# A graph network kernel: a rewritten node stage, transposes in fours behind each first layer, both row copies on VectorE

## The diff under test

The second bank of turned rows is copied by VectorE too; ScalarE has no copy left. The eight transposes of a step are split in four and four, each four behind one half's first layer, each bank with semaphores of its own. `value` and `gate` get four buffers instead of two. Nodes are numbered j * 128 + p instead of p * 98 + j, and the search takes 4 columns at a time in 25 rounds instead of 3 in 34. The first layer norm of the nodes moves from the node stage into the edge stage, between its steps (`node_mean`, `node_base`), with one square root for all nodes. The node stage has no loops: GpSimd issues all 98 gathers first, into one tile for all nodes, and then the 98 scatters; the row that crosses the middle of the edge list is mended in SBUF and no longer through HBM; the receiver's table `r_proj` is not stored any more. The float32 copy of `keep` is made at the start of `attention`. `finish` is unrolled and gathers by `R["end"]` directly.

```diff
-Q = 3
-NC = 102
+Q = 4
+NC = 100
...
-            def turn_rows(c, m):
+            def turn_rows(c, m, k):
 
                 pe.wait_ge(scanned, c + 1)
-                wait(pe, rows_ready, c * 2)
+                wait(pe, rows_ready[k], c)
                 cols = sums[m][:, :].rearrange("p (e j) -> p j e", j=J)
-                for j in range(J):
-                    last = nc.tensor.transpose(tr_ps[:, j // 4, (j % 4) * P:(j % 4 + 1) * P], cols[:, j, :], R["ident"][:, :])
-                last.then_inc(turned, 1)
+                for j in range(4):
+                    last = nc.tensor.transpose(tr_ps[:, k, j * P:(j + 1) * P], cols[:, 4 * k + j, :], R["ident"][:, :])
+                last.then_inc(turned[k], 1)
...
                     layer2(c, u)
                     if not last:
                         layer1(c + 1, (m + 1) % 4, u, round + (m + 1) // 4)
-                if not first:
-                    turn_rows(c - 2, (m + 2) % 4)
+                    if not first:
+                        turn_rows(c - 2, (m + 2) % 4, u)
 
             pe.wait_ge(weights_in, 16 * WEIGHTS)
...
-            def outs(c, b, u):
+            def outs(c, m, u):
                 n, half = c * 2 + u, slice(u * HB, u * HB + HB)
                 act.wait_ge(v_ready, n + 1)
                 if u == 0:
-                    wait(act, msg_ready, c - 1)
-                nc.scalar.activation(value[b][:, half], v_ps[:, :], ACT.Silu, bias=b2[:, :]).then_inc(gated, 1)
+                    wait(act, msg_ready, c - 3)
+                nc.scalar.activation(value[m][:, half], v_ps[:, :], ACT.Silu, bias=b2[:, :]).then_inc(gated, 1)
 
                 act.wait_ge(g_ready, n + 1)
-                nc.scalar.activation(gate[b][:, half], g_ps[:, :], ACT.Tanh, scale=0.5, bias=g2[:, :]).then_inc(gated, 1)
-
-            def to_rows(c, b, pair):
-
-                act.wait_ge(turned, c + 1)
-                wait(act, stored[b], pair * 32)
-                nc.scalar.activation(rows[b][:, :, J // 2:J, :].rearrange("p s j f -> p j s f"),
-                                     tr_ps[:, 1, :].rearrange("p (j s f) -> p j s f", s=2, f=F), ACT.Copy).then_inc(rows_ready, 1)
+                nc.scalar.activation(gate[m][:, half], g_ps[:, :], ACT.Tanh, scale=0.5, bias=g2[:, :]).then_inc(gated, 1)
 
             def step(c, m, pair, first=False, last=False):
                 hid(c, 1)
-                outs(c, m % 2, 0)
-                if not first:
-                    to_rows(c - 3, (m + 1) % 2, pair)
+                outs(c, m, 0)
                 if not last:
                     hid(c + 1, 0)
-                outs(c, m % 2, 1)
+                outs(c, m, 1)
...
-            with act.Fori(1, NI - 1) as i:
+            with act.Fori(1, LN1 + 8) as i:
+                for j in range(4):
+                    step(i * 4 + (2 + j), (2 + j) % 4, i * 2 + (j - 1) // 2)
+            act.wait_ge(var_ready, 1)
+            nc.scalar.activation(std[:, :], var[:, :], ACT.Sqrt, bias=epst[:, :], scale=1.0 / F).then_inc(std_ready, 1)
+            nc.scalar.activation(late[:, 0:1], epst[:, :], ACT.Silu).then_inc(std_ready, 1)
+            with act.Fori(LN1 + 8, NI - 1) as i:
                 for j in range(4):
                     step(i * 4 + (2 + j), (2 + j) % 4, i * 2 + (j - 1) // 2)
...
             def to_rows(c, b, pair, first=False):
 
-                dve.wait_ge(turned, c + 1)
                 if not first:
                     dve.wait_ge(stored[b], pair * 32)
-                nc.vector.tensor_copy(rows[b][:, :, 0:J // 2, :].rearrange("p s j f -> p j s f"),
-                                      tr_ps[:, 0, :].rearrange("p (j s f) -> p j s f", s=2, f=F)).then_inc(rows_ready, 1)
+                for k in range(2):
+                    dve.wait_ge(turned[k], c + 1)
+                    nc.vector.tensor_copy(rows[b][:, :, J // 2 * k:J // 2 * (k + 1), :].rearrange("p s j f -> p j s f"),
+                                          tr_ps[:, k, :].rearrange("p (j s f) -> p j s f", s=2, f=F)).then_inc(rows_ready[k], 1)
...
+            def node_mean(k, n):
+                do = Order(dve, chain, done + n)
+                cols = bass.ds(k * JB, JB)
+                x = R["base"][:, cols, :]
+                do(nc.vector.tensor_reduce(mean[:, cols], x, AX, ALU.add))
+                do(nc.vector.tensor_scalar(mean[:, cols], mean[:, cols], 1.0 / F, None, ALU.mult))
+                do(nc.vector.tensor_tensor(xc[:, :, :], x, mean[:, cols].unsqueeze(2).to_broadcast(wide), ALU.subtract))
+                do(nc.vector.tensor_tensor(sq[:, :, :], xc[:, :, :], xc[:, :, :], ALU.mult))
+                do(nc.vector.tensor_reduce(var[:, cols], sq[:, :, :], AX, ALU.add))
+                assert do.n == 5
+
+            def node_base(k, n):
+                do = Order(dve, chain, done + 14 * 5 + 1 + n)
+                cols = bass.ds(k * JB, JB)
+                x = R["base"][:, cols, :]
+                do(nc.vector.tensor_tensor(xc[:, :, :], x, mean[:, cols].unsqueeze(2).to_broadcast(wide), ALU.subtract))
+                do(nc.vector.tensor_tensor(xc[:, :, :], xc[:, :, :], var[:, cols].unsqueeze(2).to_broadcast(wide), ALU.mult))
+                do(nc.vector.scalar_tensor_tensor(x, xc[:, :, :], 0.0, x, ALU.max, ALU.add))
+                assert do.n == 3
+
+            def node_body(i, first, part, size):
+                for j in range(4):
+                    step(i * 4 + (2 + j), (2 + j) % 4, i + j // 2, i * 2 + j // 2)
+                    if j % 2 == 1:
+                        k = (i - first) * 2 + j // 2
+                        part(k, k * size)
+
+            with dve.Fori(LN1, LN1 + 7) as i:
+                node_body(i, LN1, node_mean, 5)
+            dve.sem_inc(var_ready, 1)
+            body(LN1 + 7, 0)
+            body(LN1 + 8, 0)
+            dve.wait_ge(std_ready, 2)
+            Order(dve, chain, done + 14 * 5)(nc.vector.reciprocal(var[:, :], std[:, :]))
+            with dve.Fori(LN1 + 9, LN1 + 16) as i:
+                node_body(i, LN1 + 9, node_base, 3)
+            with dve.Fori(LN1 + 16, NI - 1) as i:
+                body(i, 0)
...
+            pool.dma_start(R["base"][:, :, :].rearrange("p j f -> p (j f)"), A["x"]).then_inc(x_in, 16)
+            pool.wait_ge(upto_ready, 1)
+            pool.dma_start(before[1:P, :], upto[0:P - 1, 0:NJ]).then_inc(before_in, 16)
+            pool.dma_start(before[0:1, 1:NJ], upto[P - 1:P, 0:NJ - 1]).then_inc(before_in, 16)
...
+            for k in range(NS):
+                sp.wait_ge(sr_ready, k + 1)
+                sp.dma_start(s_tab[:, k * JB:(k + 1) * JB, :], sr[k % 2][:, :, 0:F]).then_inc(tabled[k % 2], 16)
...
-            pool.indirect_dma_start(out=got[:, :], out_offset=None, in_=edge_rows, in_offset=at(R["mend2"][:, :])).then_inc(got_in, 16)
-            pool.wait_ge(mended, 1)
-            pool.indirect_dma_start(out=sums_d, out_offset=at(R["mend2"][:, :]), in_=got[:, :], in_offset=None).then_inc(mended_out, 16)
-            pool.wait_ge(mended_out, 16)
-
-            def gather(k, b):
-
-                pool.wait_ge(staged, k + 1)
-                pool.sem_inc(turn, 1)
+            for j in range(NJ):
+                pool.indirect_dma_start(out=agg[:, j, :], out_offset=None, in_=sums_d[0:P * RUN, :],
+                                        in_offset=bass.IndirectOffsetOnAxis(ap=R["last"][:, j:j + 1], axis=0)).then_inc(agg_in[j // JB], 16)
+            for k in range(NS):
+                pool.wait_ge(sr_ready, k + 1)
                 for m in range(JB):
-                    pool.indirect_dma_start(out=agg[b][:, m, :], out_offset=None, in_=edge_rows, in_offset=at(ends[b][:, m:m + 1])).then_inc(gathered[b], 16)
-
-            def scatter(k, b):
-
-                pool.wait_ge(sr_ready, k + 1)
-                pool.sem_inc(turn, 1)
-                for m in range(JB):
-                    pool.indirect_dma_start(out=sums_d, out_offset=at(starts[b][:, m:m + 1]), in_=sr[b][:, m, F:2 * F], in_offset=None)\
-                        .then_inc(scattered[b], 16)
-
-            for k in range(3):
-                gather(k, k % 2)
-            with pool.Fori(0, HALF - 2) as i:
-                for b in range(2):
-                    scatter(i * 2 + b, b)
-                    gather(i * 2 + b + 3, 1 - b)
-            scatter(NS - 4, 0)
-            gather(NS - 1, 1)
-            for k in range(NS - 3, NS):
-                scatter(k, k % 2)
+                    j = k * JB + m
+                    pool.indirect_dma_start(out=sums_d, out_offset=bass.IndirectOffsetOnAxis(ap=R["start"][:, j:j + 1], axis=0),
+                                            in_=sr[k % 2][:, m, F:2 * F], in_offset=None).then_inc(scattered[k % 2], 16)
             for b in range(2):
-                pool.wait_ge(scattered[b], 16 * JB * HALF)
+                pool.wait_ge(scattered[b], 16 * JB * (NS // 2))
 
...
+            def center(k):
+
+                base = R["base"][:, k * JB:(k + 1) * JB, :]
+                dve.wait_ge(agg_in[k], 16 * JB)
```

(98 more changed lines are left out.)

291 lines of the change are left out of this document (104 added, 187 removed).

## What the kernel has to compute

```python
def reference(x, src, dst, edge_attr_64, W1, b1, W2, b2, G1, g1, G2, g2, Ws, bs, Wr, br, aw, ab):
    h = relu(layernorm(x))                                   # 12500 x 64
    m = silu(silu(edge_attr_64 @ W1 + b1) @ W2 + b2) * sigmoid(silu(edge_attr_64 @ G1 + g1) @ G2 + g2)
    x = x + h + segment_sum(m, dst)                          # 412500 edges, dst sorted
    h = relu(layernorm(x))
    s, r = h @ Ws + bs, h @ Wr + br                          # 4 heads of 16
    logits = mish(s[src] + r[dst]) . aw + ab                 # per edge and head
    alpha = softmax of logits over the edges of each dst
    return x + segment_sum(alpha * s[src], dst)
```

## Where the time went without the edit

| what | us |
|---|---|
| median of three runs (lowest, highest) | 6280.47 (6277.43, 6291.46) |
| the profiled execution's own time | 6288.42 |
| its span in the profile | 6286.7 |
| VectorE busy over the span | 4335.8 (69%) |
| GpSimd busy over the span | 3697.2 (59%) |
| ScalarE busy over the span | 2904.5 (46%) |
| TensorE busy over the span | 1071.1 (17%) |

### Its profile

One profiled execution on the slowest core, in us unless ns is written; L12 is line 12 of the kernel. 1 busy time (PEld: TensorE's weight loads), 2 busy tenths in 40 slices (PEclk: granted clock), 3 DMA queues, 4 the chain that ended last, 5 costly groups with the idle time before them and its releaser, 6 DMA issues. The chain is left out here.

```text
span 6286.7 us, 44367 instructions
## 1 busy us (share of the span) xinstructions
PE 1071.1 (17%) x8383; PEld 482.1 (8%) x8383; DVE 4335.8 (69%) x4205; ACT 2904.5 (46%) x3362; POOL 3697.2 (59%) x3752
## 2 busy tenths in 40 slices
PE   6888888521000000000000000000000000000000
PEld 2333333221000000000000000000000000000000
DVE  6888877653756767777677667776767776677772
ACT  6888888500433434444434434444434344344440
POOL 2444410166766666666666666666666666666646
PEclk9999999755555555555555555555555555555555
DMA  6777777522222222222222222222222222222212
GB/s 205 236 237 238 236 238 237 156 53 62 73 65 64 76 73 68 77 77 71 72 68 74 77 67 75 77 77 67 77 65 76 76 73 71 77 64 77 76 50 50
DMA packets 315379, 632.93 MB, mean 101 GB/s; under 512 B 113557, under 2 KB 118775, under 8 KB 315106
## 3 DMA queue, kind: packets, MB, share of 16 engines
q1 hardware_dynamic: 193456, 507.80, 24.1%
q0 software_dynamic: 119776, 124.71, 10.9%
q10 hardware_dynamic: 2128, 0.23, 0.0%
HBM read 393.02 MB, written 239.40 MB: 101 GB/s over the span
## 5 line engine op out<-in xcount | busy, mean ns | idle before, releaser
L929 POOL DMA_INDIRECT se<-s_proj,idx x3168 | 3004.5, 948 | 1462.7 <-issue 954.0
L1168 PE MATMUL a_ps<-r_ident,r_state 128*4 128x128 f32 x1 | 0.4, 372 | 4629.4 <-DVE drop L1197 4629.4
L947 ACT ACTIVATE held_ps<-r_keep 128x1536 f32 (+1 forms) x135 | 196.3, 1454 | 1236.7 <-issue 859.9
L994 ACT ACTIVATE arows<-work_ps 128x1632 f32<-128x1632 f32 x135 | 206.8, 1532 | 1043.5 <-issue 831.1
L1063 DVE TENSOR_TENSOR_SCAN work_ps<-work_ps,wse 128x1632 f32<-128x1632 f32 x135 | 481.3, 3565 | 134.7 <-issue 131.8
L1055 DVE TENSOR_TENSOR wse<-se,ex_ps 128x1536 f32<-128x1536 f32 x135 | 373.6, 2768 | 242.8 <-ACT ex_ps L985 125.1
L1017 DVE SCALAR_TENSOR_TENSOR rnew<-held_ps,rs 128x1536 f32<-128x1536 f32 x135 | 372.8, 2762 | 234.4 <-issue 213.2
L403 DVE TENSOR_TENSOR_SCAN sums<-keepb,sums,msg 128x1024 f32<-128x1024 bf16 x201 | 470.9, 2343 | 0.0
L326 ACT ACTIVATE hidden<-h_ps,r_b1g 128x1024 f32<-128x1024 f32 x404 | 459.5, 1138 | 15.5 <-PE h_ps L272 15.5
L283 PE MATMUL v_ps<-hidden,r_w2g 64*64 64x512 f32 x1616 | 438.1, 612 | 160.7 <-ACT gate L336 144.5
L1024 DVE TENSOR_TENSOR_SCAN held_ps<-held_ps,rnew 128x1536 f32<-128x1536 f32 x135 | 454.3, 3365 | 4.6
(11 more groups left out here) (185 smaller groups left out, 4001.1 us busy)
## 6 DMA issues: line engine op xcount, KB each, us to landing
states<-arows SPq DMA_DIRECT2D x135, 864.0 KB
rs<-sums SPq DMA_DIRECT2D x135, 768.0 KB
edges<-in_edge_attr SPq DMA_DIRECT2D x202, 512.0 KB, 4.2
sums<-rows SPq DMA_DIRECT2D x402, 256.0 KB
keepb<-keep SPq DMA_DIRECT2D x404, 128.0 KB, 3.2
se<-s_proj,idx POOLq DMA_INDIRECT x3168
x_tile<-in_x SPq DMA_DIRECT2D x14, 224.0 KB
s_proj<-sr SPq DMA_DIRECT2D x14, 224.0 KB
```

What stands on the lines that cost most here:

```text
L929: pool.indirect_dma_start(out=se[b][:, k, :], out_offset=None, in_=D["s_proj"], in_offset=bass.IndirectOffsetOnAxis(ap=node[:, k:k + 1], a ...
```

## A guess before measuring

A chain of four stages summed by stage, ScalarE leading the edge stage before and VectorE after, GpSimd setting the node stage: 6280 + 15 (edge) - 62 (node) - 5 (last) = 6228 us, range 6175 to 6280.

## Measured

Change in run time: +1.0%.

The kernel after takes 6345.56 us (median of 7 runs, 6335.26 to 6358.43), against 6282.07 us before (median of 8). The ratio is 1.0101, with a 95% interval of 1.009 to 1.0113: slower by 63 us. The profiled execution took 6357.03 us, with a span of 6355.9 us.

The account below looks back on a forecast made before the run.

Parts of the forecast that it names:

- The leader changes to VectorE: Edge stage: with 0.68 us more a step VectorE, not ScalarE, leads; -0.2 us in each of some 40 plain steps.
- The search in groups of four: Edge stage: searching four columns at a time adds about 0.15 us to VectorE's 5.1 us a step.
- The layer norm pieces: Edge stage: node work moved in, 28 pieces standing in 56 steps, brings those steps to 6.0 to 6.6 us: +25 us.
- The node stage saves 62 us: Node stage: without staging, gathers first and then scatters, 255 us from 1201, ending at 1456 instead of 1518.
- GpSimd's floor of 252 us: Node stage: GpSimd sets it; 98 gathers at 958 ns plus 0.30 us and 98 scatters at 1031 plus 0.28 us.
- a block's chain: Node stage: VectorE and TensorE need about as long for a block as its seven scatters, 9.2 us; two blocks wait ready.
- The dropped round trip of the mended row: Start of the node stage: it begins without this round trip and without staging, -20 us.
- Attention stays: Attention stage: no change in its time, so no term in the sum.
- the last stage: Final stage of the kernel: it loses its staging copies, -5 us.
- The way to the other side: Edge stage: VectorE with both copies leads, its semaphore gaps exposed, 6.1 us in 202 steps; about 6300 us; slower 0.11.
- its +90: Edge stage: lengthening in us if all 202 steps take 6.1 us with VectorE leading.
- The chance of slower, 0.11: Whole kernel: probability given to a slower result, beside faster 0.79 and same 0.10.

## Looking back

### Why the prediction was wrong

The prediction said 6228 us, 54 us faster than before; the kernel took 6345.56 us, 63 us slower. The main cause: the edge stage was lengthened by 97.8 us, because VectorE, which leads its search steps once it copies both banks of rows, was given a wider search (four columns of nodes at a time instead of three) and the first layer norm as well. Measured as a chain of kernels by the start of the stage's last scan, one trace each: 1190.7 us before; 1145.3 with the new edge pipeline alone (both copies on VectorE, transposes in fours, four buffers: -45); 1204.0 with the search in groups of four on top (+59); 1288.5 in the kernel after, with the layer norm pieces and the index work between the steps (+84). Leaving the pieces out of the kernel after made it 100 us faster; in the traces 70 us of that lie in the steps that held pieces, and 27 in search steps whose code is the same. Putting the second copy back on ScalarE made the kernel after 96 us faster. Each of the three loads costs in the presence of the others, so their shares depend on the order in which they are added.

Point by point:

- *The leader changes to VectorE, which needs 5.1 us in a plain step; little is won, -0.2 us in each.* In search steps this is right: in two of the four steps of a round VectorE never waits for another engine, and in a third it waits about 0.7 us in only half of the rounds, those in which TensorE's clock had just fallen. In plain steps it is not: VectorE works 4.69 us of 5.13 and waits 0.35 to 0.56 us for ScalarE's gate in each. The forecast had added the copy to 4.42 us, a mean over a stretch of which more than half was search; in plain steps of the kernel before (900 to 1150 us) VectorE works 4.08 us. That 5.1 came out was luck. The gain was larger than forecast: plain steps went from 5.54 to 5.13 us, -0.41. Most of it is the order and the buffers, not the copy: with ScalarE copying in the new order, a plain step takes 5.21 us.
- *The search in groups of four adds about 0.15 us to a step.* This is the step that failed. It was costed as VectorE's work on the same number of columns, in the mean, so that VectorE would need about 5.25 us, and nothing was put into the sum for the search stretch (from the 4th to the 107th scan); that stretch went from 595 to 651 us, +56. Even the steps in which VectorE waits for no other engine take 5.84 to 6.04 us. In the kernel before with the new pipeline, the round of four steps took 22.4 us with threes; with fours, and nothing else changed, 25.0 to 26.4, most of it in one step, where TensorE's results reach ScalarE up to 2.9 us late while GpSimd issues the round's gathers. In the kernel after, TensorE's clock is at half rate for 3.4 us behind 13 of the 22 longest of these waits. The kernel before had a wait of 1.6 us there in each round, shown below, and the prediction passed over it.
- *The layer norm pieces bring 56 steps to 6.0 to 6.6 us: +25 us.* The levels were nearly right (6.73 and 6.08 us), the sum was not, and it didn't follow from them either: 56 steps at 6.0 to 6.6 instead of 5.66 us are 19 to 53 us. Against the steps of before the pieces cost 42 us, and against the 5.13 to 5.18 us that the steps have without them, 70. The step beside a piece isn't shorter for it: TensorE waits 2.90 us before transposes that need VectorE's row copy, ScalarE 3.89 us for the layer behind them, and VectorE then 1.03 us for the gate. The four buffers of value and gate don't prevent this. The index arithmetic, moved from the end of the stage towards its middle, is not hidden either: its step takes 10.65 us, and took 9.45 at the end.
- *The node stage saves 62 us.* It saved 25.9. GpSimd's floor of 252 us was right (98 gathers at 958 ns, 98 scatters at 1011, 0.30 us between them), and 281.9 us were measured from the first gather to the last scatter against a forecast of 255 and 297.7 before. GpSimd's waits for VectorE shrank from 45 to 31 us only, five of them, up to 12.6 us long: the forecast let a block's chain through VectorE, ScalarE and TensorE keep pace with the seven scatters, and it did not always. The dropped round trip of the mended row brought 12.4 us, not 20 (31.0 to 18.6 us from the last scan to the first gather).
- *Attention stays, the last stage gives 5 us.* -2.0 and -0.7 us.
- *The way to the other side: VectorE, with both copies, leads with its gaps exposed, 6.1 us in all 202 steps, about 6300 us.* That is the side on which it ended, and VectorE's load is the cause in its larger part, but not by the copies alone: with them and nothing else on top the stage became 45 us shorter. The 97.8 us lie near its +90 partly by luck: search steps (6.32 us) and steps with pieces rose above 6, plain steps took 5.13. The chance of slower, 0.11, was too low: the rows showed VectorE 78% busy with 15% of work about to be added.

The wait that the prediction passed over, ScalarE in one search round of the kernel before:

```profile
418.83 0.69 ACT L333 ACTIVATE value<-v_ps,b 128x512 f32<-128x512 f32 x1 [1.59 <-PE v_ps L283]
```

The Trainium skill, "Perfetto Trace Analysis", section "Optimization Strategy", says that interleaving stretches with different most-contended engines may help. Here it did not: the moved work belonged to the engine that leads the stretch it was moved to, and cost 70 us there, against 13.5 us that the whole node stage won beyond its shorter start.

What stays open: why TensorE's increments arrive late while the gathers are issued. The wait follows the search in fours and VectorE's load: with both copies on VectorE it is gone with threes and in the one round in which GpSimd paused for 3.5 to 3.8 us, and with the second copy on ScalarE the long step is 5.9 us instead of about 8. In the kernel before it is 1.6 us. Kernels with the same search code differ by 27 us over the search, one trace each, and whether by program or by execution isn't shown. Instruction loading is ruled out by the trace of the kernel after, which has no instruction DMA between 75 and 698 us. The mechanism wasn't isolated. What limits a plain step in the new order is open too.

### What to carry to other kernels

An engine that is 78% busy behind a leader at 87% has less room than it seems: compare the two after the move, step form by step form (a mean over search steps and plain steps is neither), and add to the new leader whatever else the change gives it, at full price. Check a pause that recurs once a round before changing the size of the round: its length isn't proportional to the work. When a change has parts, time them alone: here one part (transposes in fours and four buffers, put into the kernel before) made it 67 us faster, and the rest turned it into a loss of 63 us. Before a difference of 3 or 4% in one stretch of two traces is read as an effect, look at how far executions of one kernel lie apart.

### What the runs showed of the hardware

- In one search round of the kernel after (increments at 405.98 to 407.57 us), TensorE's semaphore increments come 2.2 to 2.9 us after the modelled end of its matmuls (0.01 to 0.08 us in the steps around), with the granted clock at 1.00, during a series of GpSimd's indirect DMAs. The profile names such waits "remote"; there are 22 of them, 76.1 us in all.
- The granted clock fell to 0.50 for 3.4 us behind 13 of these 22 waits, once after 2.23 us of idle TensorE; the transposes of that stretch took 1.12 us for four instead of 0.71. It fell behind an ordinary wait too: after the 2.90 us in which TensorE waited for VectorE's row copy. Between 100 and 1150 us it stood at half rate 26 times in the kernel after and never in the kernel before.
- Two kernels whose edge code is the same up to the 107th scan took 625 and 651 us from the 4th scan to it, one trace each; their totals lay within 14 and 23 us over four and seven executions.
